# Last group of the last stage: GpSimd adds the merged bias to the residual stream early, VectorE closes in two passes

**Profiler page.** How to read it: one execution, slowest core, us unless ns; L and a number is a source line. 1 busy time by engine, 2 the same in 40 slices (tenths; PEclk the granted TensorE clock), 3 DMA queues, 4 the chain that set the end, 5 groups by cost and what they waited for, 6 DMA issues and landing times. The chain is left out here.

```text
span 2111.4 us, 59069 instructions
## 1 busy us (share of the span) xinstructions
PE 1922.8 (91%) x19932; PEld 1434.8 (68%) x19932; DVE 1512.7 (72%) x4436; ACT 1331.9 (63%) x2940; POOL 1198.9 (57%) x1544
## 2 busy tenths in 40 slices
PE   5888888888884999999999689999999699999997
PEld 2555555555553677777777557777777599999997
DVE  3999998999984233333333379999998688888877
ACT  3766666666662222222222279999998598888985
POOL 5588888888867688888888622111111033333334
PEclk8999999999995999999999889999999899999999
DMA  3122222222202655555555413111110011111111
GB/s 100 49 67 71 69 66 69 70 66 66 71 29 62 180 160 162 163 161 162 164 161 163 138 42 135 40 40 40 42 45 5 16 36 42 42 42 42 42 42 36
DMA packets 113823, 168.80 MB, mean 80 GB/s; under 512 B 19234, under 2 KB 66747, under 8 KB 113572
## 3 DMA queue, kind: packets, MB, share of 16 engines
q1 hardware_dynamic: 87940, 105.09, 17.9%
q0 software_dynamic: 25760, 62.09, 9.2%
HBM read 121.79 MB, written 45.32 MB: 79 GB/s over the span
## 5 line engine op out<-in xcount | busy, mean ns | idle before, releaser
L1277 ACT ACTIVATE b_hT<-b_hbank,b_w 128x512 f32<-128x512 f32 (+1 forms) x156 | 98.2, 630 | 321.3 <-PE b_hbank L1247 321.3
L1221 POOL DMA_INDIRECT done<-b_y,b_row x270 | 263.5, 976 | 49.7 <-issue 45.7
L353 POOL DMA_INDIRECT sent<-a_xn_mid,a_pos_cur x256 | 260.1, 1016 | 46.3 <-issue 43.8
L1303 DVE TENSOR_SCALAR b_hT<-b_hbank,b_w 128x512 f32<-128x512 f32 (+1 forms) x156 | 105.7, 678 | 227.5 <-PE b_hbank L1247 227.5
L1257 PE MATMUL b_bank<-b_w,b_hT 128*128 128x128 f32 x2160 | 255.8, 276 | 1.0 <-DVE b_hT L1303 1.0
L1257 PEld LDWEIGHTS b_bank<-b_w,b_hT 128*128 128x128 f32 x2160 | 249.1, 193 | 1.2 <-DVE b_hT L1303 1.2
L1247 PE MATMUL b_hbank<-b_xT,b_w 128*128 128x512 f32 (+1 forms) x624 | 246.7, 538 | 0.8 <-DMA b_w<-pack_dram 0.8
L1495 POOL TENSOR_TENSOR c_k_early<-c_xn,const_k_decay 64x512 f32<-64x512 f32 x32 | 40.8, 1275 | 332.1 <-ACT c_xn L1703 332.1
L1247 PEld LDWEIGHTS b_hbank<-b_xT,b_w 128*128 128x128 f32 x624 | 113.3, 192 | 87.3 <-issue 82.9
L1220 POOL TENSOR_TENSOR b_spacer<-b_fill 128x192 f32<-128x192 f32 x266 | 137.7, 518 | 52.8 <-DVE b_y L1311 41.5
L1861 DVE TENSOR_TENSOR c_masked<-c_bank,const_decay 128x512 f32<-128x512 f32 x256 | 162.6, 678 | 4.8 <-PE c_bank L1590 4.2
(11 more groups left out here) (249 smaller groups left out, 4487.3 us busy)
## 6 DMA issues: line engine op xcount, KB each, us to landing
b_w<-pack_dram SPq DMA_DIRECT2D x78, 258.0 KB
b_w<-pack_dram SPq DMA_DIRECT2D x78, 256.0 KB
c_rows<-done SPq DMA_DIRECT2D x32, 512.0 KB, 3.8
b_x<-sent SPq DMA_DIRECT2D x57, 260.0 KB, 2.7
d_b_all<-b_rows SPq DMA_DIRECT2D x32, 256.0 KB, 3.4
out_dram<-h_all SPq DMA_DIRECT2D x32, 256.0 KB, 2.3
b_b<-pack_dram SPq DMA_DIRECT2D x78, 64.5 KB
tv<-tv_dram SPq DMA_DIRECT2D x1, 4736.0 KB, 16.2
```

What stands on the lines that cost most here:

```text
L353: pool.indirect_dma_start(out=sent_d, out_offset=bass.IndirectOffsetOnAxis(ap=pos_cur[:, g.par, b, k:k + 1], axis=0), in_=xn_mid[:, g.par, ...
L1221: pool.indirect_dma_start(out=done_d, out_offset=bass.IndirectOffsetOnAxis(ap=row[:, s.k, j:j + 1], axis=0), in_=y[:, s.par, j, :], in_off ...
```

**Timings so far.**

| What | Value |
|---|---|
| time, median of three runs | 2113.67 us (2109.09 to 2115.45) |
| the profiled execution's own time | 2113.13 us |
| its span in the trace | 2111.4 us |
| TensorE matmul (PE) busy | 1922.8 us, 91% of the span |
| VectorE (DVE) busy | 1512.7 us, 72% |
| ScalarE (ACT) busy | 1331.9 us, 63% |
| GpSimd (POOL) busy | 1198.9 us, 57% |
| stores of the output, `out_dram<-h_all` | 32 of 256.0 KB, 2.3 us from issue to landing |

**Computes.**

```python
    res = x + out                      # out = relu(x W1m + b1m) W2m + b2m, weights merged per sequence
    mu = res.mean(axis=-1, keepdims=True)
    var = res.var(axis=-1, keepdims=True)
    return (res - mu) * jax.lax.rsqrt(var + LN_EPS) * lng + lnb
...
h = h + _L1_ffn_ref(_layernorm(h, axis=-1), ...)
return h
```

**Modification.** For the group with `is_last` (pass `PASSES - 1`, group 3) alone:

- GpSimd adds `lnb` to the group's block of `h_all` right after it has added `b2` to `res`, ahead of its closing work for the group before (`shift_last`), and does nothing else for this group.
- VectorE computes `(res - mean) * lng` per 128x128 block, then the reciprocal of the deviation, then `that * rstd + h` into `h_all` per block (`close_last`): eight scalar-tensor-tensor operations where there were four tensor-scalar ones.
- The store of this group waits for VectorE's last step instead of GpSimd's. The counts of `close_step` are shifted by one where the early addition counts.

All other groups keep their work.

```diff
+        def is_last(q, i):
+            return q.n == PASSES - 1 and i == PG - 1
+        def closed(q, i):
+            n = (q.n * PG + (i + 1)) * 3
+            return n + 1 if is_last(q, i + 1) else n
+        LAST_SHIFTED = (NG - 2) * 3 + 1
+        LAST_NORM = (NG - 1) * 2
...
             def store(q, i):
-                sp.wait_ge(close_step, (q.n * PG + (i + 1)) * 3)
+                if is_last(q, i):
+                    sp.wait_ge(norm_step, LAST_NORM + 3)
+                else:
+                    sp.wait_ge(close_step, closed(q, i))
...
+            def shift_last(q, i):
+                if is_last(q, i):
+                    x = h_all[:, bass.ds(q.n * SEQS + i * GB, GB), :]
+                    pool.wait_ge(x_again, q.n * PG + (i + 1))
+                    pool.tensor_tensor(x, x, over(ln_gb[:, 1, :].unsqueeze(1), [P, GB, D]),
+                                       ALU.add).then_inc(close_step, 1)
             def close(q, i):
+                if is_last(q, i):
+                    return
...
                     add_b2(q, 3)
+                    shift_last(q, 3)
                     close(q, 2)
...
+            def close_last(q, i):
+                n = q.n * PG + (i + 1)
+                dve.wait_ge(ln_step, 2)
+                dve.wait_ge(r_mv_ready, n)
+                for b in range(GB):
+                    x = res[:, i % 2, b, :]
+                    s = v.scalar_tensor_tensor(out=x, in0=x, scalar=r_mv[:, b, 0:1], in1=ln_gb[:, 0, :],
+                                               op0=ALU.subtract, op1=ALU.mult)
+                s.then_inc(norm_step, 1)
+                dve.wait_ge(r_std_ready, n)
+                v.reciprocal(r_rstd[:], r_std[:]).then_inc(norm_step, 1)
+                dve.wait_ge(close_step, LAST_SHIFTED)
+                dve.wait_ge(norm_step, LAST_NORM + 2)
+                for b in range(GB):
+                    h = h_all[:, q.n * SEQS + i * GB + b, :]
+                    s = v.scalar_tensor_tensor(out=h, in0=res[:, i % 2, b, :], scalar=r_rstd[:, b:b + 1], in1=h,
+                                               op0=ALU.mult, op1=ALU.add)
+                s.then_inc(norm_step, 1)
             def r_normalise(q, i):
+                if is_last(q, i):
+                    close_last(q, i)
+                    return
```

More of the change, by code:

```diff
@@ L2198, in close @@
                 pool.tensor_tensor(r, r, over(ln_gb[:, 0, :].unsqueeze(1), [P, GB, D]), ALU.mult).then_inc(close_step, 1)
-                pool.wait_ge(close_step, n * 3 - 2)
+                pool.wait_ge(close_step, closed(q, i) - 2)
                 pool.tensor_tensor(r, r, over(ln_gb[:, 1, :].unsqueeze(1), [P, GB, D]), ALU.add).then_inc(close_step, 1)
-                pool.wait_ge(close_step, n * 3 - 1)
+                pool.wait_ge(close_step, closed(q, i) - 1)
                 at = bass.ds(q.n * SEQS + i * GB, GB)
```

**Predicted.** The unhidden chain behind the last matmul was taken as the bound: its 6.70 us tail falls to 2.5 to 4.7 us, likeliest gain 3.4 us, giving 2110.3 us, 8 in 10 between 2106.5 and 2114.0.

**Effect.** About level: a run takes 0.17% less time than it did.

| What | Before | After |
|---|---|---|
| time, median of 22 runs each, taken side by side | 2111.70 us (2108.48 to 2117.46) | 2108.35 us (2102.98 to 2114.10) |
| ratio, 95% interval | 1 | 0.9983 (0.9975 to 0.9991) |
| the profiled execution's own time | 2113.13 us | 2109.92 us |
| its span | 2111.4 us | 2108.2 us |
| DVE / POOL instructions | 4436 / 1544 | 4440 / 1542 |

The kernel became faster by 0.17%, with an interval of 0.09% to 0.25%: clear of zero and under 0.3%. The difference of the two medians is 3.35 us, the interval of the ratio is worth 1.9 to 5.3 us.

A forecast was written before the change was run, and what follows sets the result against it.

The forecast's parts named there:

- within 0.3%: Whole kernel: the outcome class for a time less than 0.3% from the time before, given a chance of 0.88.
- The end as one chain: Behind the last matmul: VectorE, ScalarE, VectorE, GpSimd and store run unhidden, 6.70 us plus 2.7 us for the store.
- The early addition fits the gap: GpSimd before the last group's closing: the bias addition of 1.26 us fits into 2.60 us of idle time.
- The feared collision: Group before the last: the early addition runs into VectorE's normalising there and costs 1.0 us; part of the slow case.
- The price of the eight operations: Last group's closing on VectorE: 0.29 to 0.44 us per 128x128 scalar-tensor-tensor operation, 2.3 to 3.5 us for all eight.
- What the first pass loses beside GpSimd: VectorE's first closing pass: GpSimd's work for the group before runs until about 2104.0, costing up to 1.0 us.
- The likeliest gain: Tail behind the last mean and variance: 3.4 us or 0.16% saved, within a range of 2.0 to 4.2 us.
- the slow rival: Closing work: collision and waits on GpSimd eat the gain, the rest drifts by 6.4 us: 2120.5 us; chance of slower 0.03.

**Why the prediction was right in direction and size, and where it missed.**

The forecast was 2110.3 us, 0.16% below the median known then, and "within 0.3%" as by far the likeliest. Measured were 2108.35 us and a ratio of 0.9983 (0.9975 to 0.9991). That the time came out about 2 us under the forecast lies with the time before: three launches had given 2113.67 us, 22 gave 2111.70 us.

**The main cause.** The time fell because the last group's closing work, which stands alone at the end of the program, became shorter: from the end of the last mean and variance to the last closing operation it took 6.70 us before and 4.10 us after. Behind that the store takes 2.74 and 2.76 us, so the 2.60 us go straight into the span. The early bias with all else as before brought 1.33 us of it (a tail of 5.37 us); the two passes on VectorE in place of the normalising and GpSimd's last two operations brought the other 1.27 us. In the other order the shares are 1.61 us for the two passes with the bias added late (a tail of 5.09 us) and 0.99 us for its early place.

**The end as one chain: held.** The prediction took the 6.70 us tail and the store of 2.7 us as one chain that no engine hides. With both closing passes left out, and the group before closed by one operation instead of three, the tail took 0.63 us and the launch 0.9975 (0.9964 to 0.9986) of the time before; a tail paid in full would give 0.9971. The span again ended 2.74 us behind the last step.

**The early addition fits the gap: held.** The prediction put GpSimd's addition of the bias into the 2.60 us in which GpSimd waited for the group before to be normalised. It ran from 2096.84 to 2098.10, GpSimd was still idle for 1.38 us behind it, and the group before was normalised in 1.11 us as ever. The feared collision with that normalising did not come. Put behind GpSimd's closing of the group before, the same addition lengthened the tail by 0.99 us, to 5.09.

**The price of the eight operations: held for one pass.** The prediction took 0.29 to 0.44 us for each scalar-tensor-tensor operation, from busy time over count in an earlier stage. Undisturbed the four of a pass took 1.14 us, 0.29 us each. The 0.44 us was no price of the operation alone: that group's single operations took 335 to 1369 ns, with a median of 340, so a few long ones raised its mean; what held those isn't shown.

**What the first pass loses beside GpSimd: mis-sized.** The prediction allowed up to 1.0 us, taken over from the tensor-scalar form of the old normalising (2.10 us beside GpSimd, 1.11 without). Measured was 1.51 us: 2.65 us beside GpSimd's closing of the group before, 1.14 us with that closing cut to one early operation. The reason is where the pass starts. The old normalising had to wait for the deviation and the reciprocal first and began 0.58 us behind the last aggregate, the operation that ends the mean and variance (2101.96 to 2102.54), when the second of GpSimd's three operations was about to end, so that only one of its four waited (1328 ns, against 332 to 339 for the shortest and the median). In the trace of the kernel before:

```profile
2101.44 1.26 POOL L2200 TENSOR_TENSOR d_res<-d_res,d_ln_gb 128x512 f32<-128x512 f32 x1
...
2102.78 1.26 POOL L2203 TENSOR_TENSOR h_all<-h_all,d_res 128x512 f32<-128x512 f32 x1
```

```profile
L2775 DVE TENSOR_SCALAR d_res<-d_res,d_r_mv,d_r_rstd x4: 332/339/1328, 2102.5 to 2104.3; 128x128 f32<-128x128 f32 x4
```

The new pass needs neither, began 0.12 us behind the aggregate (2101.34 to 2101.46), and met the last 0.63 us of one operation of GpSimd, which ended at 2102.09, and the whole of the next, which ended at 2103.43. Its first operation lasts 781 ns and its second 1418 ns, against 344 ns undisturbed; each is stretched to 0.15 us behind the end of one operation of GpSimd. With a third operation of GpSimd put there the pass took 3.65 us. So the earlier start bought nothing: the old normalising ended 2.68 us behind the aggregate, the new pass 2.77 us. The parts of the new tail are 0.12 us to the start, 2.65 us for the first pass, 0.19 us for the reciprocal's share and 1.14 us for the second pass, together 4.10. The tail's gain was 2.60 us, inside the forecast 2.0 to 4.2 and below its likeliest 3.4.

The Trainium skill, page "SBUF — State Buffer", section "Who interferes with whom", says that a VectorE instruction with two SBUF inputs contends with a GpSimd instruction that reads SBUF. The trace agrees: 2.65 us against 1.14 us for the same four operations. GpSimd's operations kept their 1.26 us.

**The likeliest gain came out near by luck.** The forecast 3.4 us and the 3.35 us between the two medians agree, but the tail gives only 2.60 us of them. The ratio's middle is worth 3.6 us, and its interval (1.9 to 5.3 us) holds the 2.60 us. Whether the rest is more than scatter stays open: in the two profiled executions 0.62 us of the 3.2 us between the spans were there before the tail began, and the first stage, which the change leaves alone, had already started its last masking operation 2.8 us earlier in the one than in the other. The time given for the slow rival, 2120.5 us, isn't the sum of its terms either: 2113.67 us, with the gain eaten and a drift of 6.4 us on top, is 2120.1 us.

**What to carry to other kernels.**

Behind the last matmul every operation on the closing chain counts in full, so a special case for the last group alone can pay: here 2.60 us of a 6.70 us tail. Move whatever doesn't depend on the last result (a bias on the residual stream) into an idle gap ahead of it, and look who still runs beside the engine that closes: 1.51 us of the 4.10 us left are VectorE waiting for GpSimd's closing of the group before, so that closing is the next thing to move (no run here moved it with its whole work kept). A gain of a few microseconds is read from the length of the stretch in the trace, since the 22 launches of each kernel spread over 9 and 11 us.

**What the runs showed of the hardware.**

- A VectorE operation on two SBUF tensors does not merely slow down beside a GpSimd operation that reads SBUF: it stretches to the end of that operation. 128x128 scalar-tensor-tensor operations took 344 ns undisturbed, and up to 1418 ns beside a GpSimd operation of 1.26 us, which itself did not become longer. The stretched ones ended 0.15 us behind GpSimd's, at 2102.24 and 2103.58 against 2102.09 and 2103.43.
- Without GpSimd, four operations on two tensors cost 1.14 us and four with one tensor (tensor-scalar) 1.11 us. Beside it both are held: 2.65 us where the pass met the last 0.63 us of one GpSimd operation and the whole of the next, 2.10 us where it met the last 0.16 us of one and the whole of the next.
- The start of the tail moved between 2099.80 and 2105.60 us over six executions of kernels whose work is alike up to the last two groups. The mean granted clock of TensorE went with it, from 0.962 and 0.964 (2099.80 and 2100.13) down to 0.956 (2105.60). The launches of the changed kernel show the same: the six at 0.962 spanned 2101.3 to 2107.1 us, the four at 0.954 to 0.956 2111.2 to 2112.4 us. The start of the first stage's last masking operation already spread over 6.8 us (642.8 to 649.6).
